# Products of the values: one block of three chunks in one head, instead of one chunk in each of three heads

## The chip, the cores and the metric

The kernel runs on one core of one Trainium2 chip. The metric is the device time of one execution in microseconds (us). Before the change the median of three runs was 1365.93 us (1362.31 to 1366.89).

## What is computed

The reference takes 16 images of 224 x 224 x 3 and 16 texts of 128 x 192. It has four parts:

- tokens: each image becomes 196 patches with four shifted copies, normalised and projected to 192 numbers. With the text that is N = 324 rows of 192 for each image.
- attention over these rows, with 12 heads of 16 numbers and a shared latent of rank 64.
- a layer norm, a router over 8 experts, of which each row takes two, with a hidden size of 512.
- the two results are weighted, summed and added to the row.

The attention, which is the part that the change touches, is this:

```python
latent = einsum('bnh,rh->bnr', hidden_states, basis_w)
head_mats = core / nh + (head_residual - mean(head_residual, axis=0))
scores = einsum('bnr,hrs,bms->bhnm', latent, head_mats, latent) / sqrt(r)
probs = softmax(scores, axis=-1)
v = (einsum('bnh,oh->bno', hidden_states, value_w) + value_b)   # 12 heads of 16
ctx = einsum('bhnm,bhmd->bhnd', probs, v)
```

## The kernel before

Four stages follow each other: `tokenize`, `attention`, `experts`, `combine`. Each engine has its own program with its own order, and semaphores tie them together. The changed lines are in TensorE's program of `attention`.

`attention` runs a body for each image `i` (16 of them; the middle ones in a loop of two, with `p` as the buffer's parity). The body goes through 12 heads `h`. In head `h` TensorE works on two images at once:

- `query(i+1, h)` (L1389, L1390): the queries of the next image into `ps_q`. ScalarE copies them to `q_hi` (L971), VectorE takes the rest as `q_lo` (L1135). `ps_q` has one buffer, so the next query waits for `q_lo_ready`.
- `scores_by_key(i, h)` (L1425, L1426): eight matmuls into `ps_t`, in two halves. ScalarE takes the exponentials to `probs` (L979), 2 per head.
- sometimes a piece of `products` (below).
- `scores_by_query(i+1, h)` (L1401): four matmuls into `ps_s`, for the row maximum of the next image. It waits until VectorE has taken the maximum of head `h-1` (L1140), since `ps_s` has one buffer.
- work that hangs on single heads: at head 5 the transposes of the normalised rows `xn` of image `i+2` (`transpose_x`, L1365), at 6 its latents (L1372) and values (L1379), at 1, 2 and 7 steps of the router for image `i-2`, at 3, 8 and 11 the transposes of finished products (`turn_products`, L1456).

VectorE's order in head `h` of the body is: `q_lo` of head `h`, small steps, the maximum of head `h`, further steps. At head 4 these further steps include the scaling of the last image's products (L1158), steps of the router, and the normalisation of image `i+2` into `xn` (L1113).

**Products.** The 12 heads form three groups of four. `products(i, p, g, ...)` multiplies the probabilities of a group by its values. The 324 keys are three chunks `c` of 108, and each chunk has four matmuls, one per head of the group, side by side in column strips of 32 of the array (L1447). They are float32 and leave two records each, so a chunk is 8 records. The three chunks add up in `ps_v`; ScalarE copies it to `ctx_sb` (L955) at head 6, at head 10, and at head 1 of the next body.

Before the change, the chunks 0, 1 and 2 of group 0 run in the heads 4, 5 and 6, those of group 1 in the heads 8, 9 and 10. Chunk 0 of group 2 runs at the end of the body, behind head 11. Its chunks 1 and 2 run in head 0 of the next body, behind `scores_by_query(i+1, 0)` and ahead of `scores_by_key(i, 0)`. At the start of a body stands `maximum_rows` (L1408): it waits for the maxima of all 12 heads and transposes them. ScalarE copies the result (L962) and sends it by a DMA into a row of `q_lo` (L967), and `scores_by_key(i, 0)` waits for that DMA (L1415).

Of the kernel before, what the change touches and what calls it, by code (L numbers as in the profile page):

```python
# [14 lines left out]
IMAGES, SIDE, CH = 16, 224, 3  # L15
# [488 lines left out]
HEADS, RANK = 12, 64  # L504
# [7 lines left out]
GROUP = 4  # L512
# [27 lines left out]
def attention(nc, txt, basis_w, core, head_residual, value_w, value_b, router_w, h_dram, h2_dram, rows_dram, kept,  # L540
# [9 lines left out]
    with ExitStack() as ctx:  # L550
        def sb(name, shape, dt=F32):
            return ctx.enter_context(nc.sbuf_tensor(name, shape, dt))
# [4 lines left out]
        def sem(name):  # L557
            return ctx.enter_context(nc.semaphore(name))
# [67 lines left out]
        place = sb("place", [128, NTILES, TOPK])  # L626
# [28 lines left out]
        values_ready = sem("values_ready")  # L655
# [8 lines left out]
        probs_ready = sem("probs_ready")  # L664
        pv_mm = sem("pv_mm")
        ctx_ready = sem("ctx_ready")
# [13 lines left out]
        route = sem("route")  # L680
# [5 lines left out]
        ranks_ready = sem("ranks_ready")  # L686
# [29 lines left out]
        LOGITS_READ, MAX_TAKEN, PICKED = 1, 3, 15  # L716
# [628 lines left out]
        def _(pe):  # L1345
            pe.wait_ge(w_in, 16 * 8)
            pe.wait_ge(consts, 5)
            for k in range(2):
                half = slice(k * HALF, (k + 1) * HALF)
                pe.transpose(ps_m[0:HALF, 0, k * RANK:(k + 1) * RANK], basis_raw[:, half], ident[0:RANK, 0:RANK])  # L1350
                for o in range(2):
                    pe.transpose(ps_m[0:HALF, 1, k * DIM + o * HALF:k * DIM + (o + 1) * HALF], value_raw[:, o, half],
                                      ident[0:HALF, 0:HALF])
                mm = pe.transpose(ps_m[0:HALF, 0, 256 + k * EXPERTS:256 + (k + 1) * EXPERTS], router_raw[:, half],
                                  ident[0:EXPERTS, 0:EXPERTS])
# [13 lines left out]
            def latents(i):  # L1369
                pe.wait_ge(xT_ready, i + 1)  # L1370
                for k in range(2):
                    mm = pe.matmul(ps_q[:, 0:N], basisT[:, k, :, :].rearrange("p a r -> p (a r)"), xT[:, k, :],  # L1372
                                   start=(k == 0), stop=(k == 1))
                mm.then_inc(lat_mm, 1)
# [8 lines left out]
            def query(i, p, h):  # L1383
                if h == 0:
                    pe.wait_ge(lat_lo, i + 1)
                    pe.wait_ge(lat_staged, i + 1)
                if not isinstance(i, int) or i > 0 or h > 0:
                    pe.wait_ge(q_lo_ready, HEADS * i + h)
                pe.matmul(ps_q[:, 0:N], mats_lo[:, h, :, :].rearrange("p a s -> p (a s)"), lat[:, p, :], start=True, stop=False)  # L1389
                pe.matmul(ps_q[:, 0:N], mats_hi[:, h, :, :].rearrange("p a s -> p (a s)"), lat[:, p, :], start=False,  # L1390
                          stop=True).then_inc(q_mm, 1)

            def scores_by_query(i, p, h, dst=None):
                pe.wait_ge(q_hi_ready, HEADS * i + h + 1)
                if dst is None:
                    pe.wait_ge(max_ready, HEADS * i + h)
                elif h >= 2:
                    pe.wait_ge(max_ready, h - 1)
                dst = ps_s if dst is None else dst
                for c, a, b in PIECES:  # L1400
                    mm = pe.matmul(dst[0:KEYS, a:b], q_hi[:, p, h, c * KEYS:(c + 1) * KEYS], lat[:, p, a - c * N:b - c * N],  # L1401
                                   start=True, stop=True)
                mm.then_inc(s_mm, 1)

            def maximum_rows(i, p):
                pe.wait_ge(max_ready, HEADS * (i + 1))
                for c in range(3):
                    mm = pe.transpose(ps_m[0:HEADS, 1, c * KEYS:(c + 1) * KEYS], row_max[:, p, c, :], ident[0:KEYS, 0:KEYS])  # L1408
                mm.then_inc(max_turned, 1)
# [16 lines left out]
                            mm = pe.matmul(ps_t[0:KEYS, a:b], lat[:, p, keys], q_hi[:, p, h, queries], start=False, stop=True)  # L1426
                    mm.then_inc(t_mm, 1)

            def products(i, p, g, place, chunks=range(3)):

                n = GROUPS * i + g
                if 0 in chunks:
                    if g == 0:
                        pe.wait_ge(values_ready, i + 1)
                    pe.wait_ge(probs_ready, 2 * (HEADS * i + (g + 1) * GROUP))
                    if not isinstance(n, int) or n > 0:
                        pe.wait_ge(ctx_ready, n)
                    if place and g == 0:

                        pe.wait_ge(route, PICKED * (i - 2) + LOGITS_READ)  # L1440
                    if place and g == 1:

                        pe.wait_ge(ranks_ready, i - 1)
                slot = (GROUPS * p + g) % 2
                for c in chunks:
                    for b in range(GROUP):
                        mm = pe.matmul(ps_v[32 * b:32 * (b + 1), 0:N], values[:, p, c, g * GROUP + b, :],  # L1447
                                       probs[:, slot * GROUP + b, c * N:(c + 1) * N], start=(c == 0), stop=(c == 2))
                if 2 in chunks:
                    mm.then_inc(pv_mm, 1)  # L1450

            def turn_products(i, g):
                n = GROUPS * i + g
# [52 lines left out]
            def body(i, p, front, prep, post, place, send):  # L1506

                for h in range(HEADS):
                    if post and h == 0:
                        pe.wait_ge(v_ready, 2 * (i + 2) if front else 2 * IMAGES)
                        maximum_rows(i, p)
                    if front:
                        if prep and h == LATENTS_AT + 1:
                            pe.wait_ge(lat_staged, i + 3)
                        query(i + 1, 1 - p, h)
                    if post and h == 0:

                        if front:
                            scores_by_query(i + 1, 1 - p, 0)
                        products(i - 1, 1 - p, 2, False, [1, 2])
                    scores_by_key(i, p, h)
                    if h % GROUP < 3 and h >= GROUP:
                        products(i, p, h // GROUP - 1, place, [h % GROUP])
                    if front and not (post and h == 0):
                        scores_by_query(i + 1, 1 - p, h)
                    if place and h == POST_TURN:
                        pe.wait_ge(scaled_ready, 2 * (GROUPS * i - 1))  # L1530
                        pe.wait_ge(max_rows_ready, i + 1)
                        post_turn(i - 2, p)
                    if place and h == POST_LOGITS:
                        pe.wait_ge(ctx_ready, GROUPS * i)
                        post_logits(i - 2)
                    if post and h == 3:
                        if place:
                            pe.wait_ge(x2T_ready, i - 1)
                        pe.wait_ge(scaled_ready, 2 * (GROUPS * i - 1))
                        pe.wait_ge(max_rows_ready, i + 1)  # L1540
                        turn_products(i - 1, 2)
                    if prep and h == TURN_AT:
                        if post:
                            pe.wait_ge(scaled_ready, 2 * GROUPS * i)
                        pe.wait_ge(max_rows_ready, i + 1)
                        transpose_x(i + 2)
                    if prep and h == LATENTS_AT:
                        pe.wait_ge(q_lo_ready, HEADS * (i + 1) + h + 1)
                        latents(i + 2)
                    if prep and h == VALUES_AT:  # L1550
                        pe.wait_ge(xT_ready, i + 3)
                        value(i + 2)
                    if h == 8:
                        if prep:
                            pe.wait_ge(v_ready, 2 * (i + 3))
                        if post:
                            pe.wait_ge(scaled_ready, 2 * GROUPS * i)
                        pe.wait_ge(max_rows_ready, i + 1)
                        turn_products(i, 0)
                    if h == 11:  # L1560
                        pe.wait_ge(scaled_ready, 2 * (GROUPS * i + 1))
                        turn_products(i, 1)
                    if place and h == POST_RANKS:

                        pe.wait_ge(ctx_ready, GROUPS * i + 1)
                        post_ranks(i - 2)
                products(i, p, 2, False, [0])

            def epilogue():
                products(IMAGES - 1, 1, 2, False, [1, 2])  # L1570
                pe.wait_ge(scaled_ready, 2 * (GROUPS * IMAGES - 1))
                turn_products(IMAGES - 1, 2)
                for i in range(IMAGES - 2, IMAGES):

                    pe.wait_ge(scaled_ready, 2 * GROUPS * IMAGES)
                    pe.wait_ge(x2T_ready, i)
                    post_turn(i, i % 2)
                    pe.wait_ge(ctx_ready, GROUPS * IMAGES)
                    pe.wait_ge(ranks_ready, i)
                    post_logits(i)  # L1580
                    post_ranks(i)
# [593 lines left out]
```

## Time and profile before

| | us |
|---|---|
| median of three runs | 1365.93 (1362.31 to 1366.89) |
| the profiled execution | 1366.59 |
| its span, first to last instruction | 1364.6 |
| TensorE matmuls busy | 1097.2 (80%) |
| TensorE weight loads busy | 893.4 (65%) |
| VectorE busy | 842.5 (62%) |
| ScalarE busy | 621.2 (46%) |
| GpSimd busy | 367.8 (27%) |
| maxima of `ps_s` and `ps_t`, L1140 | 217.4, 186 records |
| products, L1447 | 109.4, 1152 records |
| mean granted clock of TensorE | 0.902 of 2.4 GHz |

The attention stage lies between about 259 and 890 us. Matmuls are pipelined and their ends are modelled, so a row's duration is longer than its share of TensorE's time. What a thing costs TensorE is read from the distance between starts. A number in brackets behind a row is the time for which its engine sat idle before it, and what released it.

### The profile page before, as it was taken

What the parts mean: (1) busy time and instruction counts of PE and PEld (TensorE: products, weight loads), DVE (VectorE), ACT (ScalarE), POOL (GpSimd) and SP (SyncE); (2) the same over time, 40 slices, a digit from 0 to 9 for tenths busy, and PEclk for the clock granted to TensorE, in tenths of its full rate; (3) what the DMA queues carried; (4) which work ended last, traced back from release to release, by engine and by line L of the source; (5) the groups of instructions that cost most, each with busy time, mean ns of one, the idle gap of its engine ahead of it and who ended that gap; (6) DMA issues with size and microseconds to landing.
All of it is one profiled execution on the core that took longest, in us unless ns stands there. A gap on an engine that the chain in (4) does not pass through costs nothing. (4 is left out here: it accounts for less than half of the span.)

```text
span 1364.6 us, 26914 instructions
## 1 busy us (share of the span) xinstructions
PE 1097.2 (80%) x7836; PEld 893.4 (65%) x7837; DVE 842.5 (62%) x2213; ACT 621.2 (46%) x1257; POOL 367.8 (27%) x705
## 2 busy tenths in 40 slices
PE   1669875798999999999999999933999999999500
PEld 1668873676877777777777766722788888878400
DVE  3569974766677777777777776134544444444365
ACT  0158762354555655565566555412444444444200
POOL 2112212000033332233333323264122222222232
PEclk9879995899999999999999999556899999999855
DMA  8450005000011110011111101015211111111087
GB/s 188 95 137 20 20 23 157 1 2 23 8 38 39 31 38 27 19 35 37 37 37 30 34 21 31 21 37 148 56 56 57 51 56 57 55 53 43 21 234 222
DMA packets 78853, 78.40 MB, mean 57 GB/s; under 512 B 11279, under 2 KB 69652, under 8 KB 78800
## 3 DMA queue, kind: packets, MB, share of 16 engines
q1 hardware_dynamic: 59564, 50.80, 14.1%
q0 software_dynamic: 11008, 20.76, 4.9%
q10 hardware_dynamic: 8228, 6.17, 1.8%
q8 instruction: 29, 0.48, 0.2%
q14 instruction: 24, 0.20, 0.0%
HBM read 49.53 MB, written 28.51 MB: 57 GB/s over the span
## 5 line engine op out<-in xcount | busy, mean ns | idle before, releaser
L1140 DVE TENSOR_REDUCE row_max<-ps_s 108x3 f32<-108x972 f32 x186 | 217.4, 1169 | 81.1 <-PE ps_s L1401 78.9
L979 ACT ACTIVATE probs<-ps_t 108x512 f32<-108x512 f32 (+1 forms) x384 | 202.4, 575 | 78.1 <-PE ps_t L1426 69.9
L1425 PE MATMUL ps_t<-q_lo,lat_one 65*108 65x324 f32 (+2 forms) x768 | 204.7, 301 | 9.4 <-issue 8.1
L1426 PE MATMUL ps_t<-q_hi,lat 128*108 128x324 f32 (+2 forms) x768 | 196.4, 296 | 0.0
L1425 PEld LDWEIGHTS ps_t<-q_lo,lat_one 65*108 65x108 f32 x768 | 140.3, 183 | 26.1 <-issue 18.2
L1730 POOL DMA_INDIRECT results<-result,goal_int x88 | 86.6, 984 | 247.9 <-DVE result L1871 221.0
L888 POOL TENSOR_TENSOR h_back<-h_back,scaled 98x128 f32<-98x128 f32 x96 | 35.4, 389 | 435.9 <-DVE scaled L1158 360.1
L1401 PEld LDWEIGHTS ps_s<-lat,q_hi 128*108 128x108 f32 x744 | 99.0, 175 | 66.5 <-issue 53.8
L1135 DVE TENSOR_TENSOR q_lo<-ps_q,q_hi 64x324 fp32r<-64x324 f32 x192 | 92.4, 481 | 79.7 <-ACT q_hi L971 76.5
L1401 PE MATMUL ps_s<-lat,q_hi 128*108 128x324 f32 x744 | 134.0, 303 | 8.9 <-ACT q_hi L971 7.4
L1426 PEld LDWEIGHTS ps_t<-q_hi,lat 128*108 128x108 f32 x768 | 140.7, 183 | 0.0
L971 ACT ACTIVATE q_hi<-ps_q 128x324 fp32r<-128x324 f32 x192 | 84.3, 439 | 118.5 <-PE ps_q L1390 115.7
L1964 PE MATMUL ps_y<-w_both,hT_hi 128*128 x352 | 114.4, 381 | 5.8 <-issue 3.6
L1447 PE MATMUL ps_v<-probs,values 108*32 108x324 f32 x1152 | 109.4, 464 | 0.0
L863 POOL DMA_INDIRECT rows_by_expert<-routed,place_int x96 | 94.2, 982 | 28.9 <-issue 27.2
L1784 ACT ACTIVATE hT_hi<-ps_tB 128x512 fp32r<-128x512 f32 x88 | 52.5, 597 | 107.6 <-PE ps_tB L1951 107.6
L1854 DVE TENSOR_TENSOR x_lo<-ps_x,x_hi 96x256 fp32r<-96x256 f32 x88 | 37.0, 420 | 88.3 <-ACT x_hi L1776 88.3
L486 PE MATMUL psO<-w_hi,winT_lo 108*112 108x192 f32 x252 | 70.5, 280 | 25.3 <-DVE winT_lo L390 25.3
L1866 DVE TENSOR_TENSOR hT_lo<-ps_tB,hT_hi 128x512 fp32r<-128x512 f32 x88 | 60.9, 692 | 45.3 <-ACT hT_hi L1784 45.3
L1965 PE MATMUL ps_y<-w_both,hT_lo 128*128 x352 | 88.7, 252 | 0.0
L1780 ACT ACTIVATE hidden<-ps_h 128x512 f32<-128x512 f32 x88 | 52.6, 598 | 78.1 <-PE ps_h L1943 78.1
L1964 PEld LDWEIGHTS ps_y<-w_both,hT_hi 128*128 128x128 f32 x352 | 66.5, 189 | 27.1 <-issue 27.0
(261 smaller groups left out, 2407.6 us busy)
## 6 DMA issues: line engine op xcount, KB each, us to landing
lines<-in_x SPq DMA_DIRECT2D x8, 1176.0 KB
rows<-rows_by_expert SPq DMA_DIRECT2D x88, 96.5 KB, 1.9
part<-results SPq DMA_DIRECT2D x32, 147.0 KB
w_raw<-in_L_ffn_w SPq DMA_DIRECT2D x1, 3072.0 KB, 14.8
w_raw<-in_L_ffn_w SPq DMA_DIRECT2D x2, 1536.0 KB, 12.7
part<-results SPq DMA_DIRECT2D x16, 192.0 KB
h<-tok SPq DMA_DIRECT2D x28, 84.0 KB
h_front<-h SPq DMA_DIRECT2D x16, 147.0 KB
```

What stands on the lines that cost most here:

```text
L863: pool.indirect_dma_start(rows_dram[:, :], bass.IndirectOffsetOnAxis(place_int[0:rows, p, t, k:k + 1], 0), routed[0:rows, p, k, t, :], Non ...
L971: act.activation(q_hi[:, p, h, :], ps_q[:, 0:N], ACT.Copy).then_inc(q_hi_ready, 1)
L979: act.activation(probs[:, slot, a:b], ps_t[0:KEYS, a:b], ACT.Exp, scale=SCORE_SCALE).then_inc(probs_ready, 1)
L1135: dve.tensor_tensor(q_lo[0:RANK, p, h, :], ps_q[0:RANK, 0:N], q_hi[0:RANK, p, h, :].bitcast(F32), ALU.subtract).then_inc(q_lo_ready, 1)
L1140: dve.tensor_reduce(row_max[:, p, :, h], src[0:KEYS, 0:3 * N].rearrange("p (c m) -> p c m", c=3), AX, ALU.max).then_inc(max_ready, 1)
L1401: mm = pe.matmul(dst[0:KEYS, a:b], q_hi[:, p, h, c * KEYS:(c + 1) * KEYS], lat[:, p, a - c * N:b - c * N], start=True, stop=True)
L1425: pe.matmul(ps_t[0:KEYS, a:b], lat_one[:, p, keys], q_lo[:, p, h, queries], start=True, stop=False)
L1426: mm = pe.matmul(ps_t[0:KEYS, a:b], lat[:, p, keys], q_hi[:, p, h, queries], start=False, stop=True)
L1447: mm = pe.matmul(ps_v[32 * b:32 * (b + 1), 0:N], values[:, p, c, g * GROUP + b, :], probs[:, slot * GROUP + b, c * N:(c + 1) * N], start=( ...
L1730: pool.indirect_dma_start(results_dram[:, :], bass.IndirectOffsetOnAxis(goal_int[:, u, :], 0), result[:, u, :], None, bounds_check=RESULTS ...
L1964: pe.matmul(ps_y[:, v, 0:2 * DIM], hT_hi[:, v, at], both, start=(c == 0), stop=False)
L1965: mm = pe.matmul(ps_y[:, v, 0:DIM], hT_lo[:, v, at], hi, start=False, stop=(c == INNER - 1))
```

## The change

`products` always runs the three chunks. It is called at head 4 for group 0, at head 8 for group 1, and in head 0 of the next body for the whole of group 2. The call at the end of the body is gone. In the last body's tail and the epilogue, where the pieces of group 2 followed each other already, the order doesn't change. The other engines' programs are the same.

```diff
-            def products(i, p, g, place, chunks=range(3)):
+            def products(i, p, g, place):
                 n = GROUPS * i + g
-                if 0 in chunks:
-                    if g == 0:
-                        pe.wait_ge(values_ready, i + 1)
-                    pe.wait_ge(probs_ready, 2 * (HEADS * i + (g + 1) * GROUP))
+                if g == 0:
+                    pe.wait_ge(values_ready, i + 1)
+                pe.wait_ge(probs_ready, 2 * (HEADS * i + (g + 1) * GROUP))
...
-                for c in chunks:
+                for c in range(3):
                     for b in range(GROUP):
                         mm = pe.matmul(ps_v[32 * b:32 * (b + 1), 0:N], values[:, p, c, g * GROUP + b, :],
                                        probs[:, slot * GROUP + b, c * N:(c + 1) * N], start=(c == 0), stop=(c == 2))
-                if 2 in chunks:
-                    mm.then_inc(pv_mm, 1)
+                mm.then_inc(pv_mm, 1)
...
                         if front:
                             scores_by_query(i + 1, 1 - p, 0)
-                        products(i - 1, 1 - p, 2, False, [1, 2])
+                        products(i - 1, 1 - p, 2, False)
                     scores_by_key(i, p, h)
-                    if h % GROUP < 3 and h >= GROUP:
-                        products(i, p, h // GROUP - 1, place, [h % GROUP])
+                    if h in (4, 8):
+                        products(i, p, h // GROUP - 1, place)
                     if front and not (post and h == 0):
                         scores_by_query(i + 1, 1 - p, h)
...
-                products(i, p, 2, False, [0])
 
             def epilogue():
-                products(IMAGES - 1, 1, 2, False, [1, 2])
+                products(IMAGES - 1, 1, 2, False)
```

## Rows read from the trace of the kernel before

**Rows 1.** The page's 40 slices of the span: TensorE busy, and its granted clock, in tenths.
```profile
PE   1669875798999999999999999933999999999500
PEclk9879995899999999999999999556899999999855
```

**Rows 2.** Waits, 258.8 to 847.5 us: engine, line, releaser: us in total, times, longest.
```profile
PE ps_m L1365 <- DVE xn L1113: 13.9, 13, 1.2
```

**Rows 3.** Timeline of TensorE, heads 3 and 4 of an image: start us, duration us, what.
```profile
627.28 0.31 PE L1426 MATMUL ps_t<-q_hi,lat 128*108 128x324 f32 x1
627.43 0.65 PE L1401 MATMUL ps_s<-lat,q_hi 128*108 128x324 f32 x4
627.92 0.49 PE L1456 MATMUL ps_m<-identA,ctx_sb 128*98 128x128 f32 x3
...
629.38 0.31 PE L1426 MATMUL ps_t<-q_hi,lat 128*108 128x324 f32 x1
629.61 0.75 PE L1447 MATMUL ps_v<-probs,values 108*32 108x324 f32 x8
...
630.87 0.31 PE L1389 MATMUL ps_q<-lat,mats_lo 128*128 128x324 f32 x1
```

**Rows 4.** Timeline of TensorE, head 0 of the second image.
```profile
299.93 1.30 PE L1447 MATMUL ps_v<-probs,values 108*32 108x324 f32 x16
301.16 0.39 PE L1425 MATMUL ps_t<-q_lo,lat_one 65*108 65x324 f32 x1
```

**Rows 5.** Timeline of VectorE and TensorE, heads 4 to 6.
```profile
631.07 1.17 DVE L1140 TENSOR_REDUCE row_max<-ps_s 108x3 f32<-108x972 f32 x1 [0.48 <-PE ps_s L1401]
...
634.85 0.48 DVE L1135 TENSOR_TENSOR q_lo<-ps_q,q_hi 64x324 fp32r<-64x324 f32 x1
...
636.93 0.49 DVE L1135 TENSOR_TENSOR q_lo<-ps_q,q_hi 64x324 fp32r<-64x324 f32 x1
...
634.67 0.76 PE L1365 MATMUL ps_m<-identA,xn 98*96 98x98 f32 x6 [1.02 <-DVE xn L1113]
...
638.11 1.25 PE L1372 MATMUL ps_q<-xT,basisT 96*128 96x324 f32 x4
```

**Rows 6.** Timeline of VectorE: the maxima of heads 8 to 11.
```profile
646.06 1.17 DVE L1140 TENSOR_REDUCE row_max<-ps_s 108x3 f32<-108x972 f32 x1 [0.46 <-PE ps_s L1401]
...
649.01 1.17 DVE L1140 TENSOR_REDUCE row_max<-ps_s 108x3 f32<-108x972 f32 x1 [0.76 <-PE ps_s L1401]
...
651.63 1.17 DVE L1140 TENSOR_REDUCE row_max<-ps_s 108x3 f32<-108x972 f32 x1 [0.50 <-PE ps_s L1401]
...
653.69 1.17 DVE L1140 TENSOR_REDUCE row_max<-ps_s 108x3 f32<-108x972 f32 x1 [0.43 <-PE ps_s L1401]
```

**Rows 7.** Timeline of TensorE at the boundary between two images.
```profile
615.81 0.44 PE L1408 MATMUL ps_m<-identA,row_max 108*12 108x108 f32 x3 [0.25 <-DVE row_max L1140]
...
618.11 1.30 PE L1447 MATMUL ps_v<-probs,values 108*32 108x324 f32 x16
619.43 0.39 PE L1425 MATMUL ps_t<-q_lo,lat_one 65*108 65x324 f32 x1
```

**Rows 8.** Busy time in the last image: stretch, its us, busy (records) per engine, granted clock.
```profile
851.24:887.76 36.52, 36.27 (x180) 26.66 (x180) 6.82 (x38) 16.75 (x33) 10.15 (x27) 0.52 0.07 21
```

**Rows 9.** The same view (PE, PEld, DVE, ACT, POOL, clock) of six short stretches.
```profile
337.44:340.69 3.25, 1.34 (x18) 0.49 (x17) 1.50 (x3) 0.00 (x0) 0.73 (x2) 1.00 0.59 162
...
961.90:965.30 3.40, 1.62 (x14) 0.98 (x11) 2.53 (x8) 2.10 (x5) 0.00 (x0) 1.00 0.34 87
...
614.40:617.80 3.40, 2.52 (x20) 1.23 (x19) 3.02 (x6) 1.18 (x3) 2.24 (x10) 1.00 0.00 0
633.00:636.40 3.40, 2.38 (x18) 1.95 (x19) 3.37 (x8) 0.93 (x2) 1.50 (x4) 1.00 0.25 73
...
245.10:248.50 3.40, 2.12 (x13) 1.67 (x13) 3.29 (x6) 0.88 (x2) 0.00 (x0) 1.00 0.00 0
...
340.64:347.50 6.86, 6.86 (x31) 6.80 (x32) 2.66 (x8) 3.49 (x7) 0.00 (x0) 0.50 0.00 1
```

More of the change, by code:

```diff
@@ L1427, in scores_by_key @@
                     mm.then_inc(t_mm, 1)
-            def products(i, p, g, place, chunks=range(3)):
+            def products(i, p, g, place):
                 n = GROUPS * i + g
-                if 0 in chunks:
-                    if g == 0:
-                        pe.wait_ge(values_ready, i + 1)
-                    pe.wait_ge(probs_ready, 2 * (HEADS * i + (g + 1) * GROUP))
[L1436 to L1443, printed above, removed]
+                if g == 0:
+                    pe.wait_ge(values_ready, i + 1)
+                pe.wait_ge(probs_ready, 2 * (HEADS * i + (g + 1) * GROUP))
+                if not isinstance(n, int) or n > 0:
+                    pe.wait_ge(ctx_ready, n)
+                if place and g == 0:
+                    pe.wait_ge(route, PICKED * (i - 2) + LOGITS_READ)
+                if place and g == 1:
+                    pe.wait_ge(ranks_ready, i - 1)
                 slot = (GROUPS * p + g) % 2
-                for c in chunks:
+                for c in range(3):
                     for b in range(GROUP):
```

## The prediction, made before the kernel was run

> **What bounds the kernel now.** I read the page first: in the slices of the attention stage (about 259 to 847 us) TensorE is busy nine tenths or more nearly throughout, at a granted clock of nine tenths or more [rows 1]. Only that stage holds the changed lines. There the waits come next: TensorE waits in 13 images for `xn`, up to 1.2 us each and 13.9 us together, so VectorE, not TensorE, ends something in every image [rows 2]. Then the timeline of one image (615.8 to 654.9 us, period 39.1 us; the others of the loop repeat it within 0.2), TensorE beside VectorE. Three places matter: head 4 with the normalisation behind it, heads 8 to 11, and the boundary between two images.
>
> A head is a loop through VectorE. `ps_s` has one buffer: the row maximum of a head (1.17 us) must end before the next head's scores by query may start, and VectorE meets its work in program order.
>
> **The change part by part.** The same 36 products (72 matmul records) run per image; semaphores and DMAs are the same in number; no queue of SP or POOL is passed. Only TensorE's order changes.
>
> *What a chunk costs on TensorE.* Without one, the last score matmul, the scores by query and the next thing follow at 627.28, 627.43, 627.92: 0.64 us. With one, 629.38, 629.61, 630.87: 1.49 us [rows 3]. A chunk alone in a head costs 0.85. Two together last 1.23 from start to next start (299.93 to 301.16) [rows 4], where one alone occupies 0.68 (1.49, less the gap of 0.23 ahead of it and 0.58 of the scores behind it): a second chunk behind the first costs 0.55. Three together: 0.85 + 2 x 0.55 = 1.95, against 3 x 0.85 = 2.55. So 0.60 us of TensorE's time goes per group 0 and group 1, if TensorE is what ends these places.
> The Trainium skill (TensorEngine Tiling (Array Packing), Key Properties) says that a change of tiling mode drains TensorE; the rows agree (0.85 against 0.55 for the same eight matmuls). By that rule alone the change is a gain of 1.2 us in each image, which is the first rival below.
>
> *Group 0, at head 4.* The scores by query of head 4 stand behind the products. They now start 1.95 - 0.85 = 1.10 us later, and VectorE, which had waited 0.48 us for them, starts its maximum at 1.10 later (631.07 before) [rows 5]. From there it works without a pause through maximum, scaling, picks and `xn` to the `q_lo` of head 5 at 634.85, and TensorE's transposes of `xn` start at 634.67, 3.6 us behind the maximum [rows 5]. So these transposes too come 1.10 later; that heads 5 and 6 have lost their chunks helps nothing before them, as TensorE was idle 1.02 us there. Its idle time grows to about 1.02 + 0.85 = 1.9, less the 0.2 in which the scores of head 5 wait for the maximum. Behind the transposes, head 6 without a chunk gives back up to 0.85, but the latents at 638.11 wait for `q_lo` of head 6, which VectorE's order lets end at 636.93 + 0.49 = 637.42 [rows 5]; with 0.06 for the handover they come 0.63 earlier instead. Net: 1.10 - 0.63 = +0.47 us per image, in 14 images (0 to 13): +6.6.
>
> *Group 1, at head 8.* Again the maximum of head 8 comes 1.10 later. Then heads 9, 10 and 11 are as short as VectorE's own work allows. Interval less wait, from the four maxima: 649.01 - 646.06 - 0.76 = 2.19; 651.63 - 649.01 - 0.50 = 2.12; the third, a head without a chunk, is 2.06 already [rows 6]. Sum 6.37 against 7.63 before: 1.26 gained, 1.10 lost. Net -0.2 us in 15 images: -3 (bounds: -0.60 each if VectorE could follow, 0 if not).
>
> *Group 2, at the boundary.* Its first chunk stood at the end of an image, and behind it TensorE still waited 0.25 us for the last row maximum (615.81) [rows 7]. Taking 0.7 us away there only makes that wait 0.9 long: gain 0 (bounds: 0, since the maximum's own time doesn't move, and 0.25, should the wait have been something of TensorE's). The chunk now stands before the next image's first scores, whose predecessor block grows from 1.23 to 1.78. The scores came 1.32 behind the block's start, since they also wait for the DMA of the maxima (618.11 to 619.43) [rows 7]. So +0.46 per image where that wait is small (ten images), 0 in four where it is 0.7 to 2.0 long, as at 337.44 to 340.64. Together +4.5. Heads 0 to 3 have no slack that would take it in.
>
> *The last image* has no VectorE loop; TensorE works through it at a granted clock of 0.52 [rows 8]. Joining six chunks saves about 0.5 per group there: -1.
> Plain sum: 6.6 - 3 + 4.5 - 1 = +7.1 us.
>
> *The clock.* This has the largest price. Two stretches of before that ended with a fall to 1.2 GHz had TensorE busy 1.34 of 3.25 us (337.44 on, 1.9 us of it a wait for the maxima's DMA) and 1.62 of 3.40 us (961.90 on) [rows 9]. Stretches as long at the thinnest places of an image kept 2.4 GHz: 2.52 of 3.40 at the boundary, 2.38 at the wait for `xn`; an early one kept it with 2.12 [rows 9]. The change takes the chunk (0.75 us as recorded) out of the boundary stretch, which leaves 1.77 with waits of 0.9 and 0.5 us, and makes the one at `xn` hold a wait of about 1.7: scores 0.74, transposes 0.76 and some 0.2 of the next head, 1.7. Both lie nearer the two that fell than any that held. That is 28 thin places (14 of each kind), of which one fell before. A fall at 340.69 lasted until 347.5: 6.86 us at 0.50 [rows 9], so up to 3.4 us lost; a shorter one costs half. I take 2.5, and that ten of 28 places fall, as nothing in the rows says that each will: +25. Against that: the wait at 337.44 shrinks from 1.9 to 1.4 and its fall may go (-3), and the dense block of 24 matmuls may give the last image its clock back for a few heads. It stayed low through 36.5 us [rows 8]; half of its last 22 us would be a bound of -9 (ScalarE then holds it), I take nothing. Sum for the clock: +22 (bounds: -12 if only the gains come; +70 if all 28 places fall at 2.5 each).
> The Trainium skill (TensorE: Matmul & The Clock Gate, Why this matters for your kernels) says that idle gaps between bursts of matmuls bring TensorE back to half rate. By that rule the change is a loss; row and rule agree in kind, and whether these gaps are thin enough only the traces after can show.
>
> The profiled execution took 1366.6 us around a span of 1364.6, 0.7 above the median of the runs (1365.9). 1366.6 + 7 + 22 = 1395.6; I say 1395.
>
> **The rivals.**
> *TensorE is the bound, faster.* If VectorE's order hid more than I see, each image would gain up to 2 x 0.60: 16 x 1.2 = 19 us at best; with the boundary's 4.5 against it some 12 to 15. 1353. For it: TensorE busy nine tenths or more of nearly every slice [rows 1]. Against: the wait for `xn` in 13 images, and VectorE's 0.48 wait for just the scores that are moved back. It decides if the maximum of head 4 starts less than 0.4 late. Chance 0.13.
> *Only the sum, no clock falls.* 1366.6 + 7 = 1374. For it: 1.77 is above 1.62, and no row shows what happens between 1.62 and 2.12. Chance 0.23.
> *The last image gets its clock back, and few places fall.* 7 - 9 + one or two falls: 1367, no difference. For it: the joined block is the densest TensorE work in that image. Chance 0.07.
> *Nearly every place falls.* 1366.6 + 7 + 50 = 1424. Chance 0.07.
> The forecast, with six to sixteen falls, has 0.50.
>
> **How the numbers follow.** The time is that of the likeliest case, 1395. The range goes from 1368, which takes in the plain sum, to 1422. Left out: the faster rival, half of no difference, and the very top, together about 0.2. A measurement of this kernel can tell about 0.3% (4 us) from no change. Faster: 0.13 and a little of the last-image case, 0.14. Same: 0.07. Slower: 0.79. Within the likeliest case alone: 1382 to 1412.
>
> **What would show it.** Right: products as records of 24 matmuls, 1.8 us from start to next start at the full clock; the maximum of head 4 about 1.1 us later behind the head's start; TensorE's wait for `xn` some 1.7 to 1.9 us in each image instead of 1.0; about 0.9 us of wait before the transposes of the row maxima; the scores of head 0 starting 1.78 behind the block. For the clock: a granted clock under 1.00 in many windows of 39 us between 380 and 840, with period 39.9 in images without a fall and 2 to 3 more in those with one. Wrong: the granted clock at 1.00 throughout (then 1374), or a period below 39.1 (then the faster rival and my reading of VectorE's order falls).

## The result and the profile after

| | before | changed |
|---|---|---|
| median of the runs taken with the result (four each) | 1364.12 | 1391.68 |
| ratio, 95% interval | | 1.0223 (1.0122 to 1.0325) |
| medians of a later session | 1362.35 (21 runs) | 1381.24 (7 runs) |
| ratio there, 95% interval | | 1.0116 (1.0080 to 1.0152) |
| the profiled execution, its span | 1366.59, 1364.6 | 1382.56, 1380.6 |
| from the first to the last transposes of row maxima (images 0 to 14) | 588.64 | 610.55 |

The change is slower, by 19 to 28 us. Both kernels scatter more from run to run than their intervals in one session suggest: over all sessions before lay between 1347.7 and 1372.1, the changed kernel between 1370.8 and 1401.7. The two profiled executions are 16.0 us apart; they are one execution each, and the changed one is the fastest of its four in the first session.

First the stage, as busy time per stretch (length; PE, PEld, DVE, ACT, POOL busy with records; granted clock of TensorE; DMA share; GB/s). Before:

```profile
258.82:847.46 588.64, 553.18 (x4421) 433.37 (x4422) 426.39 (x1157) 339.77 (x749) 166.21 (x401) 0.99 0.09 28
615.81:654.92 39.11, 37.12 (x301) 28.98 (x302) 29.39 (x83) 23.01 (x51) 12.96 (x32) 1.00 0.11 32
```

After, the same stage, one image, and inside that image and just ahead of it three short stretches:

```profile
262.45:873.00 610.55, 559.70 (x4412) 458.34 (x4413) 424.92 (x1157) 336.59 (x749) 165.97 (x399) 0.95 0.09 27
...
584.99:625.89 40.90, 37.67 (x302) 31.10 (x302) 29.25 (x83) 22.83 (x51) 12.98 (x32) 0.96 0.10 31
602.40:605.80 3.40, 1.72 (x15) 1.25 (x14) 3.37 (x11) 1.16 (x3) 1.78 (x4) 1.00 0.14 39
605.80:609.20 3.40, 3.40 (x18) 3.23 (x16) 2.36 (x8) 2.04 (x4) 0.00 (x0) 0.50 0.10 34
583.10:586.50 3.40, 1.96 (x13) 1.19 (x12) 2.86 (x6) 1.87 (x5) 2.52 (x11) 1.00 0.00 0
```

An image takes 40.9 us instead of 39.1, and its granted clock is 0.96 instead of 1.00. The first two short stretches show where the clock goes: behind a stretch that holds the wait for `xn`, in which TensorE was busy 1.72 of 3.40 us, it ran 3.40 us at 0.50. The last is the boundary of the same image, busy 1.96 of 3.40, and the clock held. In the stage's 15 images the clock fell 13 times: 11 times behind the wait for `xn` and twice at a boundary (793.5 and 837.9 us), behind stretches of 3.40 us in which TensorE was busy 1.85 and 1.84.

The head 4 of the next image, on TensorE and VectorE (start, duration, what, idle before it), against [rows 3, 5]:

```profile
640.14 1.84 PE L1446 MATMUL ps_v<-probs,values 108*32 108x324 f32 x24
641.91 0.74 PE L1401 MATMUL ps_s<-lat,q_hi 128*108 128x324 f32 x4
...
642.69 1.17 DVE L1140 TENSOR_REDUCE row_max<-ps_s 108x3 f32<-108x972 f32 x1 [1.57 <-PE ps_s L1401]
...
646.29 0.91 PE L1365 MATMUL ps_m<-identA,xn 98*96 98x98 f32 x6 [1.58 <-DVE xn L1113]
```

The block of 24 records takes 1.77 us from start to next start. VectorE now waits 1.57 us for the scores behind it (0.48 before), 1.09 more. From its maximum to the transposes it is 3.60 us, as before (634.67 - 631.07), and TensorE's wait for `xn` is 1.58 instead of 1.02.

The boundary, against [rows 7]:

```profile
625.89 0.44 PE L1408 MATMUL ps_m<-identA,row_max 108*12 108x108 f32 x3 [0.94 <-DVE row_max L1140]
...
628.17 1.84 PE L1446 MATMUL ps_v<-probs,values 108*32 108x324 f32 x24
...
629.94 0.40 PE L1425 MATMUL ps_t<-q_lo,lat_one 65*108 65x324 f32 x1
```

The wait for the last maximum is 0.94 instead of 0.25, and the scores of head 0 start 1.77 us behind the block's start instead of 1.32.

The last image, against [rows 8], its score matmuls up to the block of group 2, and the same in two parts:

```profile
876.95:905.75 28.80, 26.79 (x180) 20.95 (x180) 7.07 (x40) 15.69 (x33) 9.42 (x21) 0.76 0.09 27
876.95:892.50 15.55, 15.30 (x85) 12.71 (x85) 4.58 (x27) 6.80 (x13) 6.37 (x8) 0.56 0.16 50
892.50:905.75 13.25, 11.49 (x103) 8.23 (x95) 2.48 (x13) 8.89 (x20) 3.05 (x13) 1.00 0.00 1
```

It takes 28.8 us instead of 36.5: the block of its head 4 starts at 889.74, and at 892.5 the clock came back and stayed.

So the 16.0 us between the two executions are: images 0 to 14, +21.9; the last image, -7.7 and +0.2 ahead of it; what precedes the stage, +3.6; what follows, -2.0. The last two belong to stages that the change does not touch.

### The profile page after: what moved, and what is told of

Read it like the earlier page. It is cut to its first block and busy times, and to the rows that moved or that the text cites. A ratio compares the mean times of both kernels' runs of the same rounds, so it can differ in the third digit from the quotient of the medians.

```text
span 1380.6 us, 26909 instructions
## 1 busy us (share of the span) xinstructions
PE 1099.4 (80%) x7836; PEld 917.1 (66%) x7837; DVE 840.9 (61%) x2213; ACT 616.9 (45%) x1257; POOL 368.9 (27%) x705
## 5 line engine op out<-in xcount | busy, mean ns | idle before, releaser
L1401 PEld LDWEIGHTS ps_s<-lat,q_hi 128*108 128x108 f32 x744 | 105.8, 183 | 39.2 <-issue 23.8
L1446 PE MATMUL ps_v<-probs,values 108*32 108x324 f32 x1152 | 93.1, 458 | 0.4 <-ACT probs L979 0.4
L1389 PE MATMUL ps_q<-lat,mats_lo 128*128 128x324 f32 x192 | 80.4, 419 | 4.8 <-DVE q_lo L1135 2.4
```

## The experiments

Ratios are to runs of the kernel before that were shared by the kernels of a session. The period is the distance between the transposes of row maxima (L1408) in images around the tenth, from the kernel's own trace.

| kernel | median us | ratio (95% interval) | period us |
|---|---|---|---|
| changed, with the result | 1391.68 | 1.0223 (1.0122 to 1.0325) | 40.9 |
| changed, again (e11_again) | 1381.24 | 1.0116 (1.0080 to 1.0152) | 40.9 |
| e1_group0 | 1378.23 | 1.0118 (1.0043 to 1.0194) | 41.0 |
| e2_group1 | 1356.67 | 0.9955 (0.9917 to 0.9993) | 38.8 |
| e3_group2 | 1404.84 | 1.0312 (1.0230 to 1.0394) | 41.2, 44.1 in turn |
| e4_filler | 1362.51 | 1.0024 (0.9984 to 1.0064) | 39.8 |
| e5_behind | 1340.64 | 0.9850 (0.9826 to 0.9874) | 38.0 |
| e6_last | 1350.35 | 0.9906 (0.9889 to 0.9922) | 39.1 |
| e7_joined | 1332.83 | 0.9768 (0.9746 to 0.9789) | 37.7 |
| e8_both | 1330.83 | 0.9768 (0.9752 to 0.9785) | 37.7 |
| e9_g2_fill | 1363.43 | 1.0025 (0.9985 to 1.0065) | 39.6 |
| e10_tx_fill | 1378.12 | 1.0096 (1.0065 to 1.0127) | 39.8 to 41.5 |

**The three groups one at a time.**

Group 0 alone:

```diff
-                    if h % GROUP < 3 and h >= GROUP:
-                        products(i, p, h // GROUP - 1, place, [h % GROUP])
+                    if h == 4:
+                        products(i, p, 0, place)
+                    if h in (8, 9, 10):
+                        products(i, p, 1, place, [h % GROUP])
```

> Only group 0 runs as one block, at head 4; groups 1 and 2 stay as before. My theory (the block delays the scores by query of head 4, VectorE's chain to xn starts 1.1 us later, TensorE's wait there grows from 1.0 to 1.6 us and the clock falls in it): the two middle losses of the change are here. Schedule +0.3 to +0.5 us an image, +6; a fall behind the transposes of xn in most of 13 images at 1.1 to 1.5 us each, +10 to +15; the last image gets its clock back from the block at head 4, -8. Together 8 to 14 us over before. TensorE's wait for xn about 1.6 us, 13 times. Rival (the loss is at the boundary between images): no slower than before.

Measured: 15 us over before, 1 above the end of what was expected, less than its interval is wide. TensorE waits for `xn` in 13 images, 21.2 us together, 1.58 in the image shown. That image, and the stretch behind its wait:

```profile
631.21:672.20 40.99, 38.34 (x301) 30.52 (x302) 29.40 (x83) 23.04 (x51) 12.99 (x32) 0.96 0.11 31
652.80:656.20 3.40, 3.40 (x13) 2.82 (x12) 2.51 (x9) 1.70 (x4) 0.00 (x0) 0.50 0.00 0
```

Joining group 0 where the change puts it makes an image 1.9 us longer by itself, and the clock falls in 12 of the 15 images, behind the wait for `xn` in each one from 467 to 836 us. That the loss sits only at the boundary is ruled out.

Group 1 alone (`h == 8: products(i, p, 1, place)`, group 0 in three heads as before):

> Only group 1 runs as one block, at head 8; groups 0 and 2 stay as before. My theory: 1.1 us lost before the maximum of head 8, 1.3 gained behind it, so -0.2 us an image, -3 in all; no clock falls in the middle of the stage; the last image may get its clock back from head 8 on, up to -5. 3 to 8 us under before. Rival (a block of three chunks costs wherever it stands): slower than before by 5 us or more.

Measured: 6.4 us under before, inside the expected 3 to 8 (by the interval, 1 to 11). One image:

```profile
612.83:651.63 38.80, 36.90 (x301) 29.30 (x302) 29.23 (x83) 22.77 (x51) 12.96 (x32) 1.00 0.11 33
```

38.80 against 39.11 at an unbroken clock. A block of three chunks does not cost wherever it stands.

Group 2 alone:

```diff
-                        products(i - 1, 1 - p, 2, False, [1, 2])
+                        products(i - 1, 1 - p, 2, False)
...
-                products(i, p, 2, False, [0])
```

> Only group 2 runs as one block, in head 0 of the next image; groups 0 and 1 stay as before. My theory: TensorE waits 0.9 us instead of 0.25 for the last row maximum, and the scores of head 0 come 0.45 later in about ten images: +4.5; the thin place at the boundary lets the clock fall in a few images (it did in two or three of the changed kernel), +0 to +6. 4 to 10 us over before. Rival (the chunk at the end of the image was on the path, so that joining saves there what it costs in head 0): the same as before.

Measured: 41 us over before, where 4 to 10 were expected: the largest miss. Two images in a row, and a stretch at the beginning of another:

```profile
588.97:633.11 44.14, 41.48 (x302) 32.29 (x302) 29.40 (x83) 23.30 (x51) 12.97 (x32) 0.88 0.10 29
633.11:674.32 41.21, 38.55 (x302) 29.73 (x302) 29.39 (x83) 22.98 (x51) 12.98 (x32) 0.96 0.10 31
...
505.10:515.40 10.30, 10.14 (x53) 7.38 (x54) 3.58 (x11) 3.16 (x7) 5.69 (x9) 0.50 0.29 80
```

The clock falls at each boundary from image 4 on and stays low for 3.4 us in one image and 10.3 in the next. The thin boundary is a place as dangerous as the wait for `xn`, and in the changed kernel's first profile it was hit only in the last images. How busy TensorE was doesn't tell by itself which boundary is hit: the clock fell here at 505.1 behind 3.40 us with 1.99 busy, and in the changed kernel it held behind 3.40 us with 1.96. The experiments below ask why.

**The clock by itself.** The changed kernel with matmuls that nobody reads, in its two waits:

```diff
+            def filler(dst, p, count):
+                for _ in range(count):
+                    pe.matmul(dst, mats_hi[:, 0, :, :].rearrange("p a s -> p (a s)"), lat[:, 1 - p, 0:192], start=True, stop=True)
...
                         pe.wait_ge(max_rows_ready, i + 1)
+                        filler(ps_m[:, 0, 0:192], p, 14)
                         transpose_x(i + 2)
...
                         post_ranks(i - 2)
+                if front:
+                    filler(ps_v[:, 0:192], p, 10)
```

> The changed kernel with matmuls that nobody reads in TensorE's two waits of each image: 14 of 192 columns (about 1.2 us) in the wait for xn, 10 (about 0.9 us) ahead of the transposes of the row maxima. Theory (the falls of the clock in these waits are a loss of their own beside the schedule): the granted clock stays at 1.00 between the second and the fourteenth image, the schedule's waits stay, and the time falls 14 to 20 us under the changed kernel, to 3 us under or 7 over before. Rival (the falls only go along with the waits and cost nothing, since VectorE sets the pace): within 4 us of the changed kernel.

Measured: 1362.51, level with before, and 19 to 29 us under the changed kernel. The stage, and one image:

```profile
256.01:848.61 592.60, 575.97 (x4758) 479.17 (x4759) 424.03 (x1157) 334.08 (x749) 165.69 (x399) 0.99 0.09 28
...
613.77:653.61 39.84, 39.04 (x328) 32.47 (x326) 29.18 (x83) 22.68 (x51) 12.96 (x32) 1.00 0.11 32
```

Here the two parts of the loss come apart. The order alone costs 39.84 - 39.11 = 0.73 us an image. The falls cost the rest, 40.9 - 39.84 = 1.06 in an image with one fall. Over the stage, 610.55 - 592.60 = 18.0 us are the clock. The other 592.60 - 588.64 = 4.0 are 7.2 for the order in 14 images, less 3.2 in the image from 335.25 us on, in which before had its one fall (at 340.69, [rows 9]) and this kernel none. More work on TensorE, thrown away, makes the changed kernel faster; that the falls merely go along with the waits is ruled out.

The same at the boundary alone, in the kernel with only group 2 joined (10 unread matmuls, as above):

> The kernel with only group 2 joined (41 us over before), with 10 matmuls of 192 columns that nobody reads ahead of the transposes of the row maxima. Theory (nearly all of that loss is the clock that falls at the boundary between images, and the order alone costs 0.45 us an image): clock at 1.00 from the second to the fourteenth image, an image takes 39.5 to 39.6 us instead of 41.2 and 44.1, and the time is 3 to 8 us over before. Rival (the joined block costs by itself at the boundary): an image still takes over 41 us.

```profile
615.83:655.44 39.61, 37.87 (x313) 30.26 (x312) 29.42 (x83) 23.01 (x51) 13.02 (x32) 1.00 0.11 32
```

Measured: an image takes 39.61 us, 0.50 over before, as expected. The unread matmuls take 33.0 us out of images 0 to 14 (622.63 to 589.65), so nearly all that group 2 alone costs there is the clock. The total, 1.1 us over before, is below the 3 to 8: in this execution the last image kept most of its clock as well and took 23.6 us, against 36.5 in e3_group2, though the two programs are the same from its first scores on. The last image also differs between the two traces of the changed kernel itself: 28.8 us, and 24.2 in e11_again. So how long it is without its clock varies from run to run.

The changed kernel with the 14 unread matmuls in the wait for `xn`, and none at the boundary:

> The changed kernel with the 14 unread matmuls only in the wait for xn, none at the boundary. Theory (the changed kernel kept its clock at the boundary only because its falls behind xn held the images in step with the clock's rhythm; the thin boundary is open to falls of its own, as with group 2 alone): the falls move to the boundary, an image takes 41 to 44 us in part of them, and the time is no lower than the changed kernel's. Rival (with groups 0 and 1 joined the boundary keeps its clock): 39.85 us an image, as with unread matmuls in both places, 0 to 5 us over before.

```profile
627.05:668.48 41.43, 39.68 (x316) 31.77 (x316) 29.18 (x83) 22.69 (x51) 12.97 (x32) 0.96 0.10 30
668.48:708.29 39.81, 38.06 (x315) 31.29 (x315) 29.20 (x83) 22.64 (x51) 12.98 (x32) 1.00 0.11 32
```

Measured: 1378.12, within the intervals of the unaltered changed kernel (1381.24) in the same session. The falls have moved to the beginning of the images, where 9 of 15 now have one (around the tenth, 41.4 us with it, 39.8 without). So the changed kernel has two thin places in an image, and closing one opens the other. In its own two profiles a fall behind `xn` comes in image after image at nearly the same distance, 41.0 us, and one at the boundary in few (two images in the first, three in the second). That a fall behind `xn` protects the boundary after it is not so in general: in the first profile the fall at 769.65, behind `xn`, is followed by one at the next boundary, at 793.55. What decides which of the two places is hit was not tested.

The changed kernel again:

> The changed kernel once more, unaltered, on the chip of the two before it. Theory: 1382 to 1402 as on record, and one or two falls of the clock in nearly every image; where they lie may differ from the first profile. Rival (the first profile was a single case): a trace with few falls and a time near 1374.

Measured: 1381.24 median, one trace with 40.9 us in images 6 to 11 and 41.2 to 42.8 in images 1 to 4, of which three have a fall at the boundary. The first profile was no single case.

**Whether the place of the block is the cause.** Group 0 joined, behind the scores by query of head 4 instead of ahead of them:

```diff
                     scores_by_key(i, p, h)
-                    if h % GROUP < 3 and h >= GROUP:
-                        products(i, p, h // GROUP - 1, place, [h % GROUP])
+                    if h in (8, 9, 10):
+                        products(i, p, 1, place, [h % GROUP])
                     if front and not (post and h == 0):
                         scores_by_query(i + 1, 1 - p, h)
+                    if h == 4:
+                        products(i, p, 0, place)
```

> Group 0 as one block at head 4, but behind the scores by query of that head instead of ahead of them; groups 1 and 2 as before. Theory (it is the delay of the scores by query of head 4, and VectorE's chain from them to xn, that loses): the maximum of head 4 starts about 0.5 us earlier than before, the block runs in what was TensorE's wait for xn, that wait is about 0.2 us, no clock falls there. An image takes 1.1 us less than before (38.0 against 39.1), 14 images: 13 to 16 us under before, and 25 to 30 under the kernel with the block ahead of the scores. Rival (a joined block costs by its length, wherever in the head it stands): slower than before by 8 us or more, like its sibling.

TensorE's order, and VectorE's maximum of head 4, which no longer waits:

```profile
617.01 1.84 PE L1447 MATMUL ps_v<-probs,values 108*32 108x324 f32 x24
...
621.02 0.76 PE L1365 MATMUL ps_m<-identA,xn 98*96 98x98 f32 x6 [0.20 <-DVE xn L1113]
...
617.42 1.16 DVE L1140 TENSOR_REDUCE row_max<-ps_s 108x3 f32<-108x972 f32 x1
```

And one image, as busy time:

```profile
602.69:640.73 38.04, 36.78 (x302) 29.38 (x303) 29.26 (x83) 22.91 (x51) 13.01 (x32) 1.00 0.11 33
```

Measured: 1340.64, 22.7 us under before and 37 under its sibling with the block ahead of the scores, where 25 to 30 were expected. The two kernels differ by the order of two calls in one head. An image takes 38.04, the wait for `xn` is 0.20. The 14 images account for 15 us, as expected. The total of 22.7 is above the expected 13 to 16. The two traced executions are 27.3 us apart (1366.59 and 1339.25), and two things add to the 15 there: the last image took 29.5 us instead of 36.5 (its clock was low from 832.5 to 849.6 only), and before's fall at 340.69, with the wait ahead of it, is missing (3.9 to 4.9 us). That fall is missing in e6_last as well, where nothing ahead of the last image was changed, so its absence is not the work of this edit.

**The last image.** Unread matmuls in the kernel before, in the last image only, into the free bank of `ps_s`:

```diff
                         products(i - 1, 1 - p, 2, False, [1, 2])
+                        if not front:
+                            filler(p, 18)
...
                         post_logits(i - 2)
+                    if not front:
+                        filler(p, 8 if h == POST_LOGITS else 3)
```

> The kernel before, and only in the last image matmuls that nobody reads, into the bank of the scores by query, which is free there: 18 of 192 columns (1.5 us) in TensorE's wait for the maxima's DMA, 8 behind the router's logits, 3 in each head. Theory (the last image runs at 1.2 GHz because the clock falls in that wait, and does not come back by the score matmuls alone): it keeps 2.4 GHz and takes 23 to 27 us instead of 36.5, 9 to 13 us under before. Rival (ScalarE's exponentials set its pace): 3 us or less.

Measured: 13.0 us under before, the end of the expected 9 to 13. From the first score matmul to the block of group 2 it is 25.3 us (847.85 to 873.17) against 36.5. The stretch below runs from the same start to 880.00:

```profile
847.85:880.00 32.15, 29.67 (x266) 23.07 (x266) 9.52 (x53) 17.58 (x38) 13.13 (x32) 1.00 0.11 34
```

**Putting it together.** Group 0 behind the scores of head 4, group 1 joined at head 8, group 2 split as before:

> Group 0 as one block behind the scores by query of head 4, group 1 as one block at head 8, group 2 split as before. If the parts add up: 1.1 us less for group 0 and 0.33 less for group 1 (measured alone: an image took 38.80 against 39.12), so 37.7 us an image, 18 to 21 us under before. If the gain of group 1 came only from slack that the first edit uses up: as with group 0 alone.

```profile
599.93:637.62 37.69, 36.53 (x302) 29.68 (x302) 29.09 (x83) 22.70 (x51) 12.98 (x32) 1.00 0.11 34
```

Measured: 1332.83, 31 us under before. The period is the sum of the two (38.04 less 0.31 is 37.73), at an unbroken clock. The total is better than the 18 to 21 expected. In the trace, which is of the slowest of the four runs (1339.98), images 0 to 14 take 26.3 us less than in before's, 5.3 of it in the image in which before had its fall; the last image gave only 2.9.

> The kernel with group 0 behind the scores of head 4, group 1 joined and group 2 split, with the last image's unread matmuls as well. If the parts add up: 18 to 21 us from the order and 9 to 13 from the clock of the last image, so 28 to 33 us under before. Rival (the joined blocks give the last image its clock back anyway, as they did in the changed kernel): only 4 to 6 us more than the order alone.

The last image of e7_joined, and that of e8_both:

```profile
826.51:860.18 33.67, 32.51 (x180) 24.93 (x180) 7.07 (x40) 16.09 (x33) 9.46 (x21) 0.59 0.08 23
...
827.50:852.26 24.76, 24.69 (x222) 21.03 (x222) 6.84 (x39) 15.00 (x33) 9.46 (x21) 1.00 0.11 32
```

Measured: 1330.83, and the same ratio as without the unread matmuls. By the medians the rival was nearly right: the 2 us between them are not told from nothing by the intervals. But its reason, that the joined blocks give the last image its clock back anyway, fails in the traced run of e7_joined: the block of head 4 ran from 839.59 on, the clock stayed at 0.50 until 855.4, and the image took 33.7 us against 24.8. The three faster runs of e7_joined have no trace, so what the unread matmuls are worth in this order stays open. That joining the chunks is a gain of 2.3% if they stand at the right place is shown, and `e7_joined` beats both kernels of this case with no added work.

## Why the prediction held, and where its terms were off

- **Bound and mechanism.** That VectorE's chain from the maximum of head 4 to `xn` sets the time there, held: the maximum waits 1.09 us longer (1.10 predicted), and e5_behind turned the loss into a gain by leaving that chain alone. TensorE's wait for `xn` came out at 1.58, a little below the 1.7 to 1.9 predicted.
- **Cost of a chunk.** 1.77 us from start to start for three chunks (1.78 predicted).
- **Group 1.** -0.2 predicted, -0.31 measured alone (38.80). The sum behind the -0.2 took the wait out of two of its three intervals and left 0.43 us of it in the third.
- **Boundary.** +0.46 predicted, +0.45 measured (1.77 against 1.32; +0.50 for the whole image in e9_g2_fill); the wait for the last maximum 0.9 predicted, 0.94 measured.
- **Group 0.** +0.47 us an image was predicted. No run shows it alone without a fall. What the other two leave of e4_filler's 0.73 is 0.73 + 0.31 - 0.50 = +0.54, or +0.59 with 0.45 for the boundary.
- **Sum of the order.** +0.73 us an image predicted (0.47 - 0.2 + 0.46), 0.73 measured in e4_filler; there group 0 a little above and group 1 a little below their terms make up for each other.
- **The clock.** The granted clock fell as forecast, behind stretches with 1.72 us of work in 3.40 (1.7 predicted). Both sizes in this term were off, in opposite ways. I took ten falls at 2.5 us; the first profile has 13 that together cost 18.0 us, about 1.4 each, because most lasted 3.4 us, not the 6.86 of the one that I priced from [rows 9]. The product came out at 25 predicted against 18, and a steady image with a fall at 1.1 us more instead of "2 to 3".
- **The last image.** I took nothing and gave -9 as the bound. In the profiled pair it gained 7.7, in e11_again's trace 12.4. This was the term furthest off; the forecast treated the return of the clock as a rival of 0.07, and it happened together with the falls.
- **Where the places are.** I counted 14 of each kind as independent. e10_tx_fill shows that they are not: with the falls behind `xn` gone, the boundary was hit in image after image. A count of places can be right only by luck in its parts.
- **The two rules.** The Trainium skill (TensorEngine Tiling (Array Packing), Key Properties) says that a change of tiling mode drains TensorE. The trace agrees in kind: three chunks in a row take 1.77 us, one between full-array matmuls costs 0.85. But what the joining is worth depended on the place: 0.31 us an image at head 8, where the maximum comes later, and 1.07 for group 0 in e5_behind, where the block also fills a wait. The Trainium skill (TensorE: Matmul & The Clock Gate, Why this matters for your kernels) says that idle gaps between bursts of matmuls bring TensorE back to half rate. Its row speaks of gaps longer than the waits ahead of these falls, so that by the rule as it stands the change would have kept its clock. The measurement decides: the clock fell behind a single wait of 1.58 us at `xn`, and behind waits of 0.94 and 0.53 at a boundary.

How near the forecast came is in part luck. In the profiled pair the product for the falls and the last image both came out below the forecast: the clock was to cost 25 + 0 - 3 = +22 and cost 18.0 - 7.7 - 3.2 = +7.1, and the order 7.2 in images 0 to 14 where 8.1 was predicted. The rest of that pair's +16 is 1.8 ahead of the stage, behind it and ahead of the last image. So by the trace the forecast of +29 was 13 too high. The medians are +27.6 and +18.9. The other three runs of the first session, at 1388 to 1402 us, have no trace, and what they lost beyond the profiled one is not known.

## What to carry to other kernels

When a block of work on one engine is gathered into one place, ask first what the instruction behind it releases on the other engines: the same block was worth -1.1 us an image behind the scores and, worked out from the other parts, about +0.5 ahead of them. Put it where the engine waits already. And where TensorE is nearly full, count the places where the gathering leaves it thin, because a wait of a microsecond and a half, as that for `xn` here, can cost a second time through the clock; matmuls that nobody reads are a cheap test for that.

## What the runs showed of the hardware that was not expected

- In the last image of before the clock stayed at 1.2 GHz from 852.7 to 890.2 us, through score matmuls and single chunks, and came back 2.5 us behind the start of the work with group 2's joined block. In the changed kernel, e1_group0, e4_filler, e5_behind and e10_tx_fill it came back 2.7 to 4.6 us behind the start of the block of head 4. In e7_joined's trace it came back only behind the second block, that of head 8, and in e9_g2_fill and e11_again with no block since its fall. So the block may bring the clock back, but no run tested that by itself.
- The falls repeat at a distance of 41.0 us over eight images, in the changed kernel and in e1_group0, whose orders differ, and the images there take the same 41.0 us. Whether the falls set that period, and what holds the distance, was not tested.
- A fall can be worth very different amounts: about 1.1 us in the changed kernel's steady images, 4.5 in the worse images of e3_group2 (44.14 against 39.61 with unread matmuls), where the clock stayed low for 10.3 us.
- Why the low clock lasts 3.4 us in one image and 10.3 in the next in e3_group2 stays open.
